# A state-space convolution and a session MLP on one core: idle products in the setup, second-stage groups of 1280 columns with eight row buffers, masks moved to POOL

## What was changed

Three things are changed. In the setup, PE does eight products with the identity ahead of the second set of kernel rows and four (in place of one of 256 columns) ahead of the first convolution; the load of pair 3 of x is issued after the store of the first kernel rows. In the second stage, a group is five units of 256 columns, as two pieces of 512 and one of 256 (the first and the last group have four units); the piece of 256 has its own part of PSUM (ps_k), the row buffers are eight (four of them lie in wl), and z lies in the buffers of xin. POOL makes the time masks, of one byte and whole rows, and the picks, for two pairs in each step of bodies 2 to 5.

```diff
+CRING = 2 * PG
-        tmask = sb("tmask", [P, 2, HALF], F16)
-        z = sb("z", [P, ZRING, T])
+        z = xin[:, XRING - ZRING:].rearrange("p s h m t -> p s (h m t)")
+        tmask = sb("tmask", [P, PAIRS, T], U8)
...
+        early = [(q, n) for q in range(2) for n in range(4)]
+        units = early + [(q, n) for q in range(2, PAIRS) for n in range(4)]
+        counts = [4] + [FIVE] * ((len(units) - 8) // FIVE) + [4]
...
+        def hid_bank(n, b):
+
+            p = pieces[n]
+            if p.slot < 2:
+                return ps_y[:, 2 * p.slot + b, 0:p.width]
+            return ps_k[:, b, b * UNIT:(b + 1) * UNIT]
+
+        def out_bank(n):
+            p = pieces[n]
+            return ps_t[:, p.slot, 0:p.width] if p.slot < 2 else ps_k[:, 1, 0:UNIT]
...
             load_first_x(1)
+            sp.wait_ge(k_pad, 16)
+
+            store_kernels(0)
             load_first_x(3)
-            sp.wait_ge(k_pad, 16)
-
-            store_kernels(0)
             sp.wait_ge(k_stored, 16)
...
+            def time_mask(q):
+                nc.gpsimd.tensor_scalar(tmask[:, q, :], row_t[:], cols[:, q, 3:4], None, ALU.is_lt).then_inc(tmask_done, 1)
+
...
-                    if i == BODIES - 1:
-                        for n in range(2 * k, 2 * k + 2):
-                            pick_weights(i - 1 + n // PG, n % PG)
-                    elif i > 0:
-                        pick_weights(i - 1, k)
+                    if 2 <= i < 6:
+                        for q in range(8 * (i - 2) + 2 * k, 8 * (i - 2) + 2 * k + 2):
+                            pick_weights(q // PG, q % PG)
+                            time_mask(q)
...
-            nc.scalar.copy(ps_row[:], row_t[:].rearrange("p (n t) -> p n t", n=2)).then_inc(row_done, 1)
...
-            def time_mask(k):
-                need(dve, z_done, k - 1)
-                nc.vector.tensor_scalar(tmask[:, k % 2, :], ps_row[:, k % 2, :], cols[:, k // 2, 3:4], None, ALU.is_lt
-                                        ).then_inc(tmask_done, 1)
...
+            for n in range(COUNT):
+                q, own = pieces[n].q, columns(n)
+                dve.wait_ge(mm2_done, n + 1)
+                dve.wait_ge(tmask_done, q + 1)
+                need(dve, stored[q % ZRING], 16 * (q // ZRING))
+                nc.vector.scalar_tensor_tensor(z[:, q % ZRING, own], out_bank(n), b2_col[:], tmask[:, q, own],
                                                ALU.add, ALU.mult).then_inc(z_done, 1)
...
             for k in range(1, HELD - 1):
                 transpose_x(0, k)
+            idle_products(8)
             kernels(1)
             pe.wait_ge(xf_done, 1)
             transpose_x(0, HELD - 1)
-            nc.tensor.matmul(ps_k[:, 1, 0:2 * P], ident[:], xf[:, 0, 0, 0:2 * P], start=True, stop=True)
+            idle_products(4)
...
+            for n in groups[0]:
+                hidden(n)
+            for g, group in enumerate(groups):
+                if g + 1 < len(groups):
+                    for n in groups[g + 1]:
+                        hidden(n)
+                for n in group:
+                    outputs(n)
```

More of the change, by code:

```diff
@@ L1 @@
 import math
+from collections import namedtuple
 from contextlib import ExitStack
@@ L10 @@
 F16 = mybir.dt.float16
+U8 = mybir.dt.uint8
 ALU = mybir.AluOpType
@@ L31 @@
 PG = GROUP // 2
-STEPS = 2 * PAIRS
 LEAD = 3
@@ L37 @@
 ZRING = 4
+UNIT = 256
+FIVE = 5
+CRING = 2 * PG
 MAGIC = 1.5 * 2.0 ** 23
@@ L86, in build_program @@
         ones = sb("ones", [P, P])
-        duo_i = sb("duo_i", [P, DUOS, P], I32)
         chan_i = sb("chan_i", [P, 1], I32)
@@ L95, in build_program @@
         bs = sb("bs", [SESS, HID])
-        la = sb("la", [C, N])
-        ai = sb("ai", [C, N])
-        ccs = sb("ccs", [C, N, 2])
         ld = sb("ld", [C, 1])
@@ L102, in build_program @@
         tiny = sb("tiny", [C, 4])
-        terms = sb("terms", [C, 14])
         dt_c = sb("dt_c", [C, 1])
-        small = sb("small", [C, 18, N])
-        stack = sb("stack", [C, 4, P])
         zrow = sb("zrow", [C, P])
@@ L129, in build_program @@
         xl = sb("xl", [P, 2, 2, CH * B], F32R)
+        early_w = wf[:, 4:6].rearrange("p k t -> p (k t)")
+        small = early_w[0:C, 0:18 * N].rearrange("c (k n) -> c k n", n=N)
+        stack = early_w[0:C, 18 * N:18 * N + 4 * P].rearrange("c (q p) -> c q p", q=4)
+        la, ai = (early_w[0:C, 18 * N + 4 * P + n * N:18 * N + 4 * P + (n + 1) * N] for n in range(2))
+        terms = early_w[0:C, 22 * N + 4 * P:22 * N + 4 * P + 14]
+        ccs = early_w[0:C, 20 * N + 4 * P:22 * N + 4 * P].rearrange("c (n v) -> c n v", v=2)
         xf = sb("xf", [P, 2, 2, CH * B])
         xc = sb("xc", [P, PG, T])
-        hid = wf[:, 4:8].rearrange("p k (b t) -> p k b t", b=2)
-        tmask = sb("tmask", [P, 2, HALF], F16)
-        z = sb("z", [P, ZRING, T])
+        hid = wf[:, 3:8].rearrange("p k t -> p (k t)").rearrange("p (g b t) -> p g b t", g=2, b=2)
+        z = xin[:, XRING - ZRING:].rearrange("p s h m t -> p s (h m t)")
+        tmask = sb("tmask", [P, PAIRS, T], U8)
         def xf_of(q):
@@ L144, in build_program @@
         row_i = xc[:, PG - 1, :].bitcast(I32)
+        duo_i = xc[:, PG - 2, 0:DUOS * P].bitcast(I32).rearrange("p (m t) -> p m t", m=DUOS)
         ps_t = ctx.enter_context(nc.psum_tensor("ps_t", [P, 2, 512], F32))
@@ L148, in build_program, with xc_of @@
         ps_k = ctx.enter_context(nc.psum_tensor("ps_k", [P, 2, 512], F32))
-        ps_o = ps_t
-        ps_row = ps_k
         ps_first = [ps_t[:], ps_y[:, 0:2, :], ps_y[:, 2:4, :], ps_t[:]]
-        ps_h = ps_y[:].rearrange("p (s b) t -> p s b t", b=2)
+        def xc_of(q):
+            n = q % CRING
+            return xc[:, n, :] if n < PG else wl[:, n - PG, :].bitcast(F32)
+        early = [(q, n) for q in range(2) for n in range(4)]
+        units = early + [(q, n) for q in range(2, PAIRS) for n in range(4)]
@@ new lines, in build_program, with pieces_of_groups @@
+        counts = [4] + [FIVE] * ((len(units) - 8) // FIVE) + [4]
+        assert sum(counts) == len(units)
+        Piece = namedtuple("Piece", "q start width group slot at")
+        def pieces_of_groups():
+            made, first = [], 0
+            for g, count in enumerate(counts):
+                runs = []
+                for n, (q, u) in enumerate(units[first:first + count]):
+                    joins = runs and runs[-1] == (q, u - 1, 1) and not (g == len(counts) - 1 and n == count - 1)
+                    if joins:
+                        runs[-1] = (q, u - 1, 2)
+                    else:
+                        runs.append((q, u, 1))
+                first += count
+                free, at = [0, 1], 0
+                own = []
+                for q, u, wide in runs:
+                    slot = free.pop(0) if wide == 2 or 2 in [m.slot for m in own] else 2
+                    own.append(Piece(q, u * UNIT, wide * UNIT, g, slot, at))
+                    at += wide * UNIT
+                made += own if g == 1 else sorted(own, key=lambda p: p.slot != 2)
+            return made
@@ new lines, in build_program, with ends_of, before_in_slot, before_group @@
+        pieces = pieces_of_groups()
+        COUNT = len(pieces)
+        def ends_of(q):
+            return 1 + max(n for n, p in enumerate(pieces) if p.q == q)
+        def before_in_slot(n):
+            return max((m + 1 for m in range(n) if pieces[m].slot == pieces[n].slot), default=0)
+        def before_group(g):
+            return sum(p.group < g for p in pieces)
+        def columns(n):
+            return slice(pieces[n].start, pieces[n].start + pieces[n].width)
+        def hid_bank(n, b):
[3 more added lines that the diff above has]
+            return ps_k[:, b, b * UNIT:(b + 1) * UNIT]
@@ L154, in build_program, with hid_of @@
+        def out_bank(n):
+            p = pieces[n]
+            return ps_t[:, p.slot, 0:p.width] if p.slot < 2 else ps_k[:, 1, 0:UNIT]
+        def hid_of(n, b):
+            p = pieces[n]
+            return hid[:, p.group % 2, b, p.at:p.at + p.width]
         in_ld = sem("in_ld")
@@ L207, in build_program @@
         direct_rows = [sem(f"direct_rows{n}") for n in range(2)]
-        xc_loaded = [sem(f"xc_loaded{n}") for n in range(PG)]
+        xc_loaded = [sem(f"xc_loaded{n}") for n in range(CRING)]
         in_ws = sem("in_ws")
         wb_masked = sem("wb_masked")
-        row_done = sem("row_done")
         mm1_done = sem("mm1_done")
@@ L333, in _ @@
             load_first_x(1)
-            load_first_x(3)
             sp.wait_ge(k_pad, 16)
             store_kernels(0)
+            load_first_x(3)
             sp.wait_ge(k_stored, 16)
@@ L383, in load_pair @@
             def load_pair(q):
-                need(sp, out_done, 2 * (q - PG) + 2)
-                sp.dma_start(xc[:, q % PG, :], xc_rows[q * P:(q + 1) * P, :]).then_inc(xc_loaded[q % PG], 16)
+                if q >= CRING:
+                    sp.wait_ge(out_done, ends_of(q - CRING))
```

(103 more changed lines are left out.)

## The program it belongs to

```python
# x: (64, 64, 1024) f32.  First residual: a long convolution per channel
K = 2.0 * einsum('hn,hnl->hl', Ct, exp(P)).real              # (64, 1024)
y = irfft(rfft(x, n=2048) * rfft(K, n=2048)[None], n=2048)[..., :1024]
y = y + x * D[:, None]
x = x + y * (arange(1024) < len1[:, None])[:, None, :]
# Second residual: a two-layer MLP over channels, weights picked by session
xm = x * (arange(64) < channel_counts[:, None])[:, :, None]
h = einsum('bct,bch->bht', xm, W_sess[session_ids]) + b_sess[session_ids][:, :, None]
h = gelu(h, approximate=False)                               # (64, 128, 1024)
out = einsum('bht,hs->bst', h, W2) + b2[None, :, None]       # (64, 64, 1024)
x = x + out * (arange(1024) < seq_lens[:, None])[:, None, :]
```

## The kernel as it stood

| what | value |
|---|---|
| median of 3 runs | 410.45 us |
| the profiled execution's own time | 410.99 us |
| its span | 409.2 us |
| PE busy | 388.9 us (95%) |
| DVE busy | 310.4 us (76%) |
| ACT busy | 237.7 us (58%) |
| POOL busy | 127.3 us (31%) |
| PE in the chain that ended last | 85% |

### One profiled run, no edit

The page is one execution under the profiler, slowest core; times in us unless marked ns, Lnnn a source line. Parts: engine busy times, 40 slices in busy tenths (PEclk is TensorE's granted clock), DMA queues, the critical chain, the costliest instruction groups (busy, mean ns, idle before and its releaser), DMA issues.

```text
span 409.2 us, 6631 instructions
## 1 busy us (share of the span) xinstructions
PE 388.9 (95%) x2178; PEld 256.6 (63%) x2178; DVE 310.4 (76%) x580; ACT 237.7 (58%) x328; POOL 127.3 (31%) x163
## 2 busy tenths in 40 slices
PE   2599999999999999999999999998999999999994
PEld 1478778878887887888788878873323333233331
DVE  6898769797877977877878876452777777877876
ACT  5965653755656647537556543533576666666562
POOL 6301001032112012011101201231567667666665
PEclk9989999999999999999999999999999999999999
DMA  5588969879889789899897897936489999999984
GB/s 113 165 255 272 299 205 319 269 194 345 231 238 327 218 253 307 227 287 270 235 321 236 224 339 214 291 70 167 129 291 263 274 292 271 267 288 285 276 285 175
DMA packets 94288, 102.13 MB, mean 250 GB/s; under 512 B 9142, under 2 KB 78014, under 8 KB 94254
## 3 DMA queue, kind: packets, MB, share of 16 engines
q1 hardware_dynamic: 61694, 85.55, 70.2%
q10 hardware_dynamic: 32560, 16.16, 14.4%
HBM read 67.77 MB, written 33.85 MB: 248 GB/s over the span
## 4 chain that ended last, share of the span: by engine, by line
PE 85%; ACT 4%; ACTq 3%; DMA 3%; DVE 2%; issue 2%; DVEq 0%
PE ps_y L933 34%; PE ps_y L1010 15%; PE ps_t L1018 14%; PE ps_y L930 7%; PE ps_y L939 7%; PE ps_t L875 6%; DMA xin<-in_x 2%; ACTq L493 1%; ACTq L235 1%; PE ps_k L882 1%; ACT L503 1%; DMA xc<-xin 1%; ACT L515 1%; DVE z L856 1%; ACT mag L515 1%
## 5 line engine op out<-in xcount | busy, mean ns | idle before, releaser
L933 PE MATMUL ps_y<-wh,xh 128*128 128x384 f32 (+2 forms) x320 | 110.1, 344 | 0.0
L605 ACT ACTIVATE wf<-ps_y,cols 128x512 f32<-128x512 f32 x128 | 77.6, 688 | 54.1 <-PE ps_y L1010 54.0
L933 PE MATMUL ps_y<-wl,xh 128*128 128x384 f32 (+2 forms) x320 | 104.8, 327 | 0.0
L933 PE MATMUL ps_y<-wh,xl 128*128 128x384 f32 (+2 forms) x320 | 104.4, 326 | 0.0
L482 POOL TENSOR_TENSOR z<-z,xc 128x512 f32<-128x512 f32 x63 | 80.0, 1270 | 45.0 <-DVE z L856 44.9
L520 ACT COPY xf<-ps_t 128x1024 f32<-128x1024 f32 x28 | 28.5, 1017 | 96.4 <-PE ps_t L875 96.4
L457 POOL TENSOR_TENSOR wb<-ws,cols 64x128 f32<-64x128 f32 x64 | 30.9, 482 | 154.8 <-DVE xin L785 104.7
L856 DVE SCALAR_TENSOR_TENSOR z<-ps_t,b_col,tmask 128x512 f32<-128x512 f32 x64 | 47.7, 747 | 31.7 <-PE ps_t L1018 31.7
L781 DVE TENSOR_TENSOR wl<-wf,wh 128x896 fp32r<-128x896 f32 x62 | 68.8, 1116 | 1.9 <-ACT wh L551 1.5
L742 DVE TENSOR_TENSOR xl<-xf,xh 128x1024 fp32r<-128x1024 f32 x30 | 37.0, 1234 | 38.4 <-ACT xh L529 38.0
L1010 PE MATMUL ps_y<-xc,wb 64*128 64x512 f32 x256 | 63.9, 615 | 1.7 <-DMA xc<-xin 1.0
(11 more groups left out here) (147 smaller groups left out, 319.2 us busy)
## 6 DMA issues: line engine op xcount, KB each, us to landing
wf<-kr SPq DMA_DIRECT2D x31, 1024.0 KB, 8.4
xcd<-xin SPq DMA_DIRECT2D x126, 128.0 KB, 5.9
out<-z SPq DMA_DIRECT2D x31, 512.0 KB, 5.3
xc<-xcd SPq DMA_DIRECT2D x30, 512.0 KB, 4.3
xin<-in_x ACTq DMA_DIRECT2D x116, 128.0 KB, 5.8
xin<-in_x SPq DMA_DIRECT2D x12, 128.0 KB, 3.1
wf<-kr SPq DMA_DIRECT2D x4, 256.0 KB, 4.4
ws<-in_L_cond_W_sess SPq DMA_DIRECT2D x2, 256.0 KB, 4.2
```

Of the source, the lines that this page charges most:

```text
L605: nc.scalar.activation(hid[:, k % 4, b, :], ps_h[:, k % 2, b, :], ACT.Gelu, bias=cols[:, k // 2, b:b + 1]).then_inc(hid_done, 1)
L933: last = nc.tensor.matmul(dst, v[:, xs, h, cols], lags(w, (2 * k + h) % 4, c, duos), start=(c == 0 and t == 0), stop=False)
```

## On the chip

Change in run time: +5.0%.

The changed kernel takes 431.51 us (median of 4 runs, 430.69 to 432.95) against 410.57 us for the kernel before in the same series: 1.050 times as long, 95% interval 1.047 to 1.053. The forecast was 407.0 us. The profiled execution has a span of 431.2 us where the kernel before had 409.2.

What follows compares the result with a forecast made beforehand. The prediction took TensorE to bound both stages where the change acts. Second-stage turns -2.0, masks off DVE at the end -0.8, last add -0.5, setup -0.3, DVE slowed +0.2: -3.4 us, 407.0 us, range 404.6 to 410.0.

Steps and rivals of the forecast that it cites:

- POOL's masks in bodies 2 to 5 will slow DVE somewhat: First stage: POOL's masks beside DVE, busy for 125 of 160 us, were counted as 0.2 us lost.
- the strongest way to a slower time: Bodies 2 to 5: POOL behind or slowing DVE, split weights late, some 1.5 us per body, 413 us; chance of slower 0.09.
- fewer changes between hidden and output products: Second stage, steady part: 26 turns of the 32 made, 6 x 0.34 = 2.0 us less.
- Taking DVE's masks out of the end: Last four output steps: 4.55 us where four should take 3.66; without DVE's masks some 0.8 us goes.
- The last add: End of the kernel: the last add, 1.20 us on 512 columns, halves, 0.5 us less.
- The setup: Setup: idle products give back about 1 us, delayed Toeplitz loads cost 0.7 us; net -0.3 us.
- a full clock: Setup, 20 to 30 us: granted clock 0.83 loses at most 1.7 us; idle products may give back about 1 us.
- the delayed Toeplitz loads: Setup: four more issues of SP ahead of the first Toeplitz loads, counted as 0.7 us of delay.

## Review

### Why the prediction was wrong

**The main cause.** POOL's masks make POOL late, and POOL also makes an input of the first stage: the decay arguments, of which ACT takes the exponential for the kernel rows of a later body. One mask of 128x1024 (f16 to bytes) took 3.23 us in the mean, so the picks and masks of two pairs of batch elements took 10.7 us in a step (the convolution of one channel pair) for which TensorE needs 7.85. By bodies 4 and 5 the decay arguments, which stand in POOL's order behind the masks of the bodies before, came so late that ACT waited 10.3 and 11.7 us for them. Behind that wait stood ACT's loads of x and their splits into high and low parts, so TensorE starved twice. Of the 20.8 us lost between the first and the last copy of a convolution result TensorE was idle for 15.1; the other 5.7 are busy time, as it ran at its lower clock for some us after each wait. With the same masks but all decay arguments made ahead of them the kernel took 412.3 us in place of 431.5; with the masks and the moved picks put alone into the old kernel it took 430.1, where the old kernel took 411.0 in the same series.

**The step that failed: the price of POOL's work.** The prediction gave "POOL's masks in bodies 2 to 5 will slow DVE somewhat" 0.2 us, because DVE has room. It named POOL falling behind as the strongest way to a slower time, at 413 us, but put no duration on a mask, reckoned with a step of 7 us and saw the harm in late split weights; what came late were the decay arguments. The page and the timeline before had nearby rows:

```profile
L482 POOL TENSOR_TENSOR z<-z,xc 128x512 f32<-128x512 f32 x63 | 80.0, 1270 | 45.0 <-DVE z L856 44.9
...
278.42 0.40 POOL L457 TENSOR_TENSOR wb<-ws,cols 64x128 f32<-64x128 f32 x1 [0.77 <-POOL wb L457]
...
279.55 0.39 POOL L457 TENSOR_TENSOR wb<-ws,cols 64x128 f32<-64x128 f32 x1 [0.73 <-POOL wb L457]
```

POOL's residual add took 1,270 ns on 512 columns, so 1024 columns are an estimate of 2.5 us by its rate. With four picks of about 1.1 us from start to start a step is an estimated 2 x 2.5 + 4 x 1.1 = 9.4 us, over the 7.85 that TensorE leaves. And what else POOL does for the first stage was in the code: the decay arguments, one instruction at the head of a body. DVE was in fact slowed: once the waits were gone, it was busy for 140.1 us of the stretch from 100 to 260 us, in place of 125.2. TensorE was busy for all of that stretch even so.

**The second stage: right in mechanism.** Groups of 1280 columns, with fewer changes between hidden and output products, were to give 2.0 us. The turn went from 4.73 to 4.65 us on 1280 columns, so about 24 x 0.075 = 1.8 us. Taking DVE's masks out of the end was to give 0.8 us: the outputs of the last 2048 columns went from 4.55 to 3.64 us, 0.9 us. One new wait of 0.86 us, for rows still on their way just after the start, took part of this back: from first product to last, TensorE's second stage is 121.2 us, where it was 123.1.

**The last add: wrong in sign.** The prediction counted 0.5 us for a last add of half the columns. That add went from 1.20 to 0.97 us only, and it is no longer the last to end. DVE had held TensorE and POOL alike; with DVE's masks gone, POOL's adds are the slowest of the three. In the changed kernel's timeline:

```profile
423.54 4.59 POOL L552 TENSOR_TENSOR xin<-xin,wl 128x512 f32<-128x512 f32 x4 [0.40 <-DVE xin L915]
```

Four adds in a row end at 428.13, 2.9 us after TensorE; before, the last add of all ended 2.1 us after it. From TensorE's end to the end of the span it is 6.0 us in place of 4.7, so 1.3 us of the 1.9 won are lost again. This stretch is the same 6.0 us (407.8 - 401.8) in the run with the arguments made early and the old load order.

**The setup: wrong in sign.** Some 1 us was expected of a full clock, and 0.7 us against it for the delayed Toeplitz loads, -0.3 in all. Measured were +1.9 us: the first copy starts at 32.5 in place of 30.6 us. The first Toeplitz loads were issued at 17.77 in place of 16.52 us, so the delay was 1.25 us and not 0.7. SP's issue of the Toeplitz load behind them, for which ACT waits ahead of this copy, was

```profile
18.62 0.51 SPq L307 DMA_DIRECT2D wf<-kr  x1
```

before and

```profile
20.06 1.21 SPq L372 DMA_DIRECT2D wf<-kr  x1
```

in the changed kernel, 1.4 us later, as four issues of x loads (2.58 us) now stand ahead. This load landed 7.1 us behind its issue before and 7.3 after. With the load of pair 3 of x put back ahead of the store, and the decay arguments early in both kernels, the time fell by 1.6 us, from 412.3 to 410.7; a kernel with the changed load order and one mask took 411.1, so the order may be worth less than that. The clock's part was not on the path: when the old kernel ran with the masks and moved picks alone, its first convolution had the full clock (0.47 us for the first product of 512 columns, where the kernel before shows 0.77), and the first copy began at 30.5 us against 30.6. The same Toeplitz load landed 7.1 us behind its issue in both.

**What is left.** With the decay arguments early and the old load order the kernel took 410.7 us, not apart from the old one (0.9986 of its time, interval 0.9964 to 1.0008). About 1.9 us from the second stage's products, less 1.3 at its end and a first copy that starts 1.0 us later, are too small for these runs to show.

### What to carry to other kernels

Before work goes to an engine that is 31% busy, list what that engine still makes for the critical path, price the new work by its nearest row, and compare one step of it with one step of the bottleneck. POOL ran its instructions in program order here, so a small input behind a long backlog was as late as the backlog. Work that others wait for belongs at the front of a queue, and here one reordering took back 19 us. A wait of the bottleneck can cost more than its length: here 15.1 us of idle time brought 5.7 us of slower products with them. And when the second engine in a chain is relieved, look which one comes next: here POOL's adds took over the end.

### What the runs showed of the hardware

A compare of one tensor with a value per partition on POOL took 2.84 us on 1024 columns even at 182.67 and 188.10 us of the changed kernel, where DVE stood idle: 2.8 ns a column, more than the 2.5 of its add of two tensors (1,270 ns on 512), while DVE made a mask of 512 columns, from f32 in PSUM to f16, in 751 ns. The Trainium skill (GPSIMD Engine Reference, section 4.1 Engine selection) says of elementwise work on GpSimd that two inputs are about twice as slow as on VectorE and that one input runs roughly at line rate; this case's trace doesn't agree for the compare to bytes, and the measurement decides. For two inputs it agrees: POOL's add took 2.5 ns a column, where DVE's subtraction of 1024 columns took 1,234 ns in the kernel before, 1.2 a column.

Beside a busy DVE the same masks took up to 3.77 us in the changed kernel, and DVE was busy for 140.1 us of 160 with 32 masks and early decay arguments, for 127.2 with one mask. The Trainium skill (SBUF — State Buffer, section Who interferes with whom) has a VectorE instruction with two SBUF inputs contend with a GpSimd instruction that reads SBUF, and by direction the trace agrees. The size depends on the instruction: most of the difference lies in nine combinations of 128x256 (wave from nearest and turns, 1,184 ns in the mean against 437) and nine products of 128x128 (e from wave and mag, 752 against 293), while the twenty subtractions of 1024 columns (xl) took 1,229 against 1,236. With early arguments such a product took 1.17 us when it began 0.09 us behind the start of a mask, at 161.69 us, and the subtraction of 128x896 behind it took 1.08 us within the same mask.

After each of the two waits TensorE ran for a while at its lower level of 1.2 GHz. In the changed kernel it was busy for 0.7 us of the five from 185 to 190 us, and the granted clock was 0.50 from 190 to 196; it was busy for 1.7 us of the five from 225 to 230 and 1.1 of the next five, and the clock was 0.50 from 235 to 240. A product of 512 columns took 0.63 us there, where it took 0.39 at full clock. From 172 to 200 and from 228 to 256 us the granted clock was 0.88 and 0.82 in the mean, and 1.00 in the same stretches when the decay arguments were made early.
